# Reordering the last part of an attention and mixture-of-experts block on one core

**Profiler page.** The page is one execution under the profiler, slowest core; times in us unless marked ns, Lnnn a source line. Parts: engine busy times, 40 slices in busy tenths (PEclk is TensorE's granted clock), DMA queues, the critical chain, the costliest instruction groups (busy, mean ns, idle before and its releaser), DMA issues.

```text
span 869.7 us, 10573 instructions
## 1 busy us (share of the span) xinstructions
PE 775.3 (89%) x3606; PEld 353.7 (41%) x3606; DVE 539.6 (62%) x801; ACT 415.9 (48%) x760; POOL 194.2 (22%) x338
## 2 busy tenths in 40 slices
PE   4979999999997997998998799989999289989994
PEld 3522334234232332343234234246446164448883
DVE  3488884875878877777786887703382003452664
ACT  2627787787764773765575476851210022122000
POOL 3330123123123122013102201001017740000454
PEclk9969999999998998999799899988999579999998
DMA  6671233434415323411530521050003633000010
GB/s 196 179 201 47 65 110 127 95 108 148 105 53 151 75 56 116 104 38 49 134 73 1 154 68 35 2 194 2 0 10 118 218 132 109 1 0 2 25 41 33
DMA packets 51573, 73.33 MB, mean 84 GB/s; under 512 B 7232, under 2 KB 42560, under 8 KB 51520
## 3 DMA queue, kind: packets, MB, share of 16 engines
q1 hardware_dynamic: 47936, 63.93, 26.4%
q0 software_dynamic: 3072, 8.46, 2.7%
q10 hardware_dynamic: 512, 0.26, 0.1%
HBM read 45.04 MB, written 27.33 MB: 83 GB/s over the span
## 4 chain that ended last, share of the span: by engine, by line
PE 67%; DVE 14%; ACT 6%; issue 5%; DMA 2%; POOL 2%; SPq 1%; ACTq 0%; DVEq 0%; POOLq 0%
PE ps L1330 32%; PE ps L1448 11%; PE ps L1468 10%; PE ps L1420 9%; DVE negm L1006 5%; PE ps L1325 2%; DVE qk L931 2%; ACT hS L791 2%; ACT rows L718 1%; DMA w<-scrk 1%; DVE bst L910 1%; PE ps L1436 1%; PE ps L1428 1%; DVE qk L970 1%; ACT oT L698 1%
## 5 line engine op out<-in xcount | busy, mean ns | idle before, releaser
L1006 DVE TENSOR_REDUCE negm<-ps 128x2 f32<-128x1024 f32 x256 | 302.1, 1222 | 52.1 <-PE ps L1420 47.1
L791 ACT ACTIVATE hS<-ps 128x512 f32<-128x512 f32 x512 | 274.9, 599 | 107.5 <-PE ps L1468 105.7
L1420 PE MATMUL ps<-w 96*128 96x512 bf16 x512 | 163.1, 402 | 18.5 <-DVE hS L1025 11.3
L1468 PE MATMUL ps<-w 98*128 98x512 bf16 x512 | 165.9, 395 | 4.0 <-ACT hS L791 3.0
L1448 PE MATMUL ps<-hS,mix 128*17 128x512 f32 x1024 | 139.9, 619 | 0.2
L1468 PEld LDWEIGHTS ps<-w 98*128 98x128 bf16 x512 | 40.8, 99 | 161.7 <-ACT hS L791 83.6
L1197 DVE SCALAR_TENSOR_TENSOR ctxs<-qk,ps 128x512 f32<-128x512 f32 x32 | 22.0, 688 | 96.1 <-ACT qk L825 94.9
L1420 PEld LDWEIGHTS ps<-w 96*128 96x128 bf16 x512 | 49.1, 101 | 79.7 <-DVE negm L1006 17.0
L825 ACT ACTIVATE qk<-ps 128x512 f32<-128x512 f32 x32 | 19.1, 597 | 96.2 <-PE ps L1330 87.9
L1330 PE MATMUL ps<-w,hS 128*128 x256 | 55.4, 379 | 0.0
L1330 PE MATMUL ps<-fout,hS 128*128 128x256 f32 x128 | 36.2, 427 | 19.5 <-issue 19.4
(11 more groups left out here) (208 smaller groups left out, 907.2 us busy)
## 6 DMA issues: line engine op xcount, KB each, us to landing
w<-scrq SPq DMA_DIRECT2D x32, 384.0 KB, 4.1
scrq<-mix SPq DMA_DIRECT2D x16, 384.0 KB, 3.3
scrk<-mix SPq DMA_DIRECT2D x24, 256.0 KB, 2.2
scrq<-mix SPq DMA_DIRECT2D x24, 256.0 KB, 2.7
w<-scrk SPq DMA_DIRECT2D x32, 192.0 KB, 4.6
w<-scrk SPq DMA_DIRECT2D x32, 128.0 KB, 4.5
w<-in_L_ffn_W_experts_dram SPq DMA_DIRECT2D x8, 512.0 KB, 8.1
mix<-scrf SPq DMA_DIRECT2D x4, 528.0 KB
```

The costliest lines, as they stand in the source:

```text
L791: nc.scalar.activation(prob[:, kt % PROB_SLOTS, s % HG, :], slot_bank(("unit", u)), ACT.Exp, scale=SC).then_inc(s_exp, 1)
L1006: V.tensor_reduce(negm[:, gi % 2, 2 * t2:2 * t2 + 2, h], ps[:, bank:bank + 2, :], AX.X, ALU.max, negate=True).then_inc(s_re, 1)
L1420: last = MM(ps[:, bank + t, :], qs[0:STK, g, h, tt * P:(tt + 1) * P], ks[0:STK, g, h, :], start=True, stop=True)
L1468: MM(take(("unit", u)), ks[:, g, h, kt * P:(kt + 1) * P], qs[:, g, h, :], start=True, stop=True).then_inc(s_sT, 1)
```

**Old kernel.**

- median of three runs: 869.47 us
- profiled execution, its own time: 871.39 us
- span in the profile: 869.7 us
- PE busy: 775.3 us (89%)
- DVE busy: 539.6 us (62%)
- ACT busy: 415.9 us (48%)
- POOL busy: 194.2 us (22%)
- granted TensorE clock, mean: 0.939

**Computes.**

```python
x = x + tanh(g_xattn) * cross_attention(layernorm(x), ctx)       # 16 heads
src = layernorm(x)
y = rmsnorm(src + self_attention(src) @ Wo) * norm1_w            # flat: 2048 tokens
shared = swiglu(y @ W_shared_in) @ W_shared_out                  # 256 -> 2*512 -> 256
g = argmax(softmax(y @ Wg_gate + group_bias))                    # 2 groups of 4 experts
p = softmax(where(in_group(g), y @ We_gate + expert_bias, -inf)) * g_prob
w = the top 2 of p, zero elsewhere
h = swiglu(y @ W1_shared)
routed = sum over the 8 experts of (h @ W2_experts[e]) * w[:, e]
out = rmsnorm(y + shared + routed) * norm2_w
x = x + tanh(g_ffn) * out
```

**Modification.** The order of the last part becomes one list, `LAST`, that TensorE, ScalarE and the bank assignment all follow. Turns and routers stand between net tiles; the shared outputs of blocks 2 and 3 stand among the turns of the sorted rows and the routed nets; the turn of the next sorted block comes after six of eight routed tiles. GpSimd stores the x1 rows after the shared outputs of blocks 0 and 1, not ahead of all shared outputs. The first base tile goes ahead of the borders, with its squares summed after them. At the end, tile 14 is finished and stored ahead of the last tile's base and scale. VectorE adds the shared outputs at one place, after the last but one gate.

```diff
+    LAST = [("turn", 0), ("nets", 0, 0, 2), ("fa",), ("turn", 1), ("nets", 0, 2, 4), ("fo",), ("router", 0), ("turn", 2),
+            ("nets", 0, 4, 6), ("router", 1), ("nets", 0, 6, NETT), ("router", 2), ("turn", 3), ("nets", 1, 0, 2),
+            ("router", 3), ("nets", 1, 2, NETT), ("nets", 2, 0, 4), ("totals",),
+            ("nets", 2, 4, NETT), ("places",), ("nets", 3, 0, NETT), ("fout", 0), ("fout", 1), ("sorted", 0),
+            ("fout", 2), ("routed", 0, 0, 6), ("sorted", 1), ("routed", 0, 6, NETT), ("fout", 3)]
+    for b_ in range(1, B):
+        if b_ + 1 < B:
+            LAST += [("routed", b_, 0, 6), ("sorted", b_ + 1), ("routed", b_, 6, NETT)]
+        else:
+            LAST += [("routed", b_, 0, NETT)]
+    LAST += [("base", 0), ("borders",)] + [("base", t_) for t_ in range(1, NT)]
...
@@ GpSimd
-            for t in range(NT):
-                spread(scrx, t, xin[t // TT][:, t % TT, :], s_scx)
-            for j in range(NT // 2):
-                b, h = divmod(j, TT // 2)
-                pool.wait_ge(s_ea, end_emptied(f"fout{b}", h)[1])
-                for t in range(2):
-                    spread(scrs, 2 * j + t, held[:, j % NSTAGE, t * D:(t + 1) * D], s_scs[j % NSTAGE])
+            for b in range(B):
+                for j in range(b * TT // 2, (b + 1) * TT // 2):
+                    pool.wait_ge(s_ea, end_emptied(f"fout{b}", j % (TT // 2))[1])
+                    for t in range(2):
+                        spread(scrs, 2 * j + t, held[:, j % NSTAGE, t * D:(t + 1) * D], s_scs[j % NSTAGE])
+                if b == 1:
+                    for t in range(NT):
+                        spread(scrx, t, xin[t // TT][:, t % TT, :], s_scx)
...
-            for t in range(NT + 1):
-                if t < NT:
-                    result_scale(t)
-                if t:
-                    pool.wait_ge(s_fin, t)
-                    pool.indirect_dma_start(outs, ...)
+            for t in range(NT):
+                if t == NT - 1:
+                    store(t - 1)
+                result_scale(t)
+                if 0 < t < NT - 1:
+                    store(t - 1)
+            store(NT - 1)
...
@@ VectorE
-            for b in range(B - 1):
-                route_logits(b)
             gate(0)
+            gate(1)
...
             statistics(B - 1, "y", src[B - 1])
-            gate(1)
+            route_logits(0)
             gate(2)
+            route_logits(1)
             norm_y(B - 1)
             gate(3)
+            route_logits(2)
+            gate(4)
             route_logits(B - 1)
             route_shift()
-            gate(4)
+            gate(5)
             route_group()
-            gate(5)
-            for d in range(1, EPG):
-                route_rank(d)
+            route_rank(1)
             gate(6)
+            route_rank(2)
+            route_rank(3)
             route_weights()
+            gate(7)
             classes()
-            gate(7)
             lanes()
+            gate(8)
             run_numbers()
-            gate(8)
             gate(9)
...
-                if k_ >= 28:
-                    add_shared(k_ - 28)
+                if k_ == 2 * B * HT - 2:
+                    for b in range(B):
+                        add_shared(b)
             settle()
             dve.wait_ge(s_run, 1)
+            base(0)
             for j in range(len(BORDERS) // 2):
                 border(j)
-            for t in range(NT):
+            squares(0)
+            for t in range(1, NT):
+                if t == NT - 1:
+                    finish(t - 1)
                 base(t)
-                if t:
+                squares(t)
+                if t < NT - 1:
                     finish(t - 1)
             finish(NT - 1)
...
@@ TensorE: nets
-                    if t == 0 and name == "routed":
-                        end_empty(EAT[f"sorted{b}", CT - 1])
+                    if t == 0:
+                        end_empty(EAT[f"sorted{b}" if name == "routed" else f"turn{b}", CT - 1])
```

More of the change, by code:

```diff
@@ new lines, in flamingo_block @@
+    for b_ in range(1, B):
[4 more added lines that the diff above has]
+    LAST += [("base", 0), ("borders",)] + [("base", t_) for t_ in range(1, NT)]
+    for name_, *at_ in LAST:
+        if name_ in ("turn", "sorted"):
+            take_end(f"{name_}{at_[0]}", range(CT), "A")
+        elif name_ == "router":
+            take_end(f"router{at_[0]}", range(1), "V")
+        elif name_ in ("nets", "routed"):
+            take_end(f"{name_}{at_[0]}", range(at_[1], at_[2]), "V")
+        elif name_ == "fa":
+            take_end("fa", range(CT), "A")
+        elif name_ == "fo":
+            take_end("fo", range(TT // 2), "V")
+        elif name_ in ("totals", "places"):
+            take_end(name_, range(1), "V")
+        elif name_ == "fout":
+            take_end(f"fout{at_[0]}", range(TT // 2), "A")
+        elif name_ == "borders":
+            take_end("borders", range(len(BORDERS) // 2), "V")
+        else:
+            take_end("base", at_, "V")
@@ L677, in _, with store @@
             outs = out.rearrange("b l c -> (b l) c")
-            for t in range(NT + 1):
-                if t < NT:
-                    result_scale(t)
-                if t:
-                    pool.wait_ge(s_fin, t)
-                    pool.indirect_dma_start(outs, bass.IndirectOffsetOnAxis(ap=tok[:, t - 1:t], axis=0),
-                                            ostage[:, (t - 1) % 8, :], None).then_inc(s_st[(t - 1) % 8], 16)
+            def store(t):
+                pool.wait_ge(s_fin, t + 1)
+                pool.indirect_dma_start(outs, bass.IndirectOffsetOnAxis(ap=tok[:, t:t + 1], axis=0),
+                                        ostage[:, t % 8, :], None).then_inc(s_st[t % 8], 16)
+            for t in range(NT):
[5 more added lines that the diff above has]
+            store(NT - 1)
             for a in range(8):
@@ L825, in tanh, with held_shared @@
                 nc.scalar.activation(th[k % 4], end_full(f"{name}{b}", 2 * p), ACT.Tanh, scale=0.5).then_inc(s_th, 1)
-            for b in range(B - 1):
[L828 to L847, removed]
+            def held_shared(b):
+                for h in range(TT // 2):
+                    j = b * TT // 2 + h
+                    if j >= NSTAGE:
+                        act.wait_ge(s_scs[j % NSTAGE], 32 * (j // NSTAGE))
+                    nc.scalar.activation(held[:, j % NSTAGE, :], end_full(f"fout{b}", h), ACT.Copy).then_inc(s_ea, 1)
+            for name, *at in LAST:
+                if name in ("turn", "sorted"):
+                    end_turn(name, *at)
+                elif name in ("nets", "routed"):
+                    for p in range(HT):
+                        if at[1] <= 2 * p < at[2]:
+                            tanh((B * (name == "routed") + at[0]) * HT + p, name, at[0], p)
+                    if (name, at[0]) == ("nets", 1) and at[2] == NETT:
+                        act.wait_ge(s_zr, 1)
+                        nc.scalar.activation(ez[:], zr[:], ACT.Exp).then_inc(s_ez, 1)
+                elif name == "fa":
+                    for c in range(CT):
+                        nc.scalar.activation(nT[:, c, :], end_full("fa", c), ACT.Copy).then_inc(s_ea, 1)
+                elif name == "fout":
+                    held_shared(*at)
             act.wait_ge(s_run, 1)
@@ L1224, in base, with squares @@
                 end_settle("base", t)
+            def squares(t):
+                y = srows[:, t, 0:D]
                 mark(V.tensor_tensor_reduce(out=tmp[:, 0:D], in0=y, in1=y, scale=1.0, scalar=0.0, op0=ALU.mult, op1=ALU.add,
@@ L1530, in nets @@
                     o = end_take(f"{name}{b}", t)
-                    if t == 0 and name == "routed":
-                        end_empty(EAT[f"sorted{b}", CT - 1])
+                    if t == 0:
+                        end_empty(EAT[f"sorted{b}" if name == "routed" else f"turn{b}", CT - 1])
                     product(o, [(fin[:, int(name == "routed"), c, f:f + P], xT[b][:, c, :]) for c in range(CT)]).then_inc(s_ef, 1)
             HALF = NT * NCLS // 2
-            pe.wait_ge(s_wl, 16 * N_LATE)
@@ L1537, in _ @@
[L1537 to L1564, removed]
@@ L1565, in _, with self_turn, self_output_end @@
-            product(o[:, 0:NT * NCLS + NCLS], [(before_[:], oh[:])] + [(totb[:, i], upto[:, i]) for i in range(2)]).then_inc(s_ef, 1)
-            nets(3, range(NETT))
-            for b in range(B):
+            def self_turn():
+                pe.wait_ge(s_sa, B)
+                for c in range(CT):
+                    turn(end_take("fa", c), sa[(B - 1) % 2], c).then_inc(s_ef, 1)
+            def self_output_end():
+                for h in range(TT // 2):
+                    o = end_take("fo", h)
+                    if h == 0:
+                        end_empty(EAT["fa", CT - 1])
+                    row_tile(o, h, nT, fo, CT).then_inc(s_ef, 1)
@@ new lines, in totals, with places @@
+            def totals():
+                o = end_take("totals", 0)
```

(51 more changed lines are left out.)

**Estimate beforehand.** The prediction took the kernel's end to be bound by TensorE's single stream and its gaps: 869.5 - 14 + 2 - 3.5 - 4 - 2.5 - 1 = 846.5 us. It predicted 846 us, range 830 to 862.

**Outcome.** New time over old: 0.9699, so faster.

The changed kernel takes 843.87 us (median of four runs, 842.85 to 844.53) against 869.58 us (median of four): the ratio is 0.9699 with a 95% interval of 0.9659 to 0.9738. The profiled executions are 869.7 and 841.0 us long, 28.7 us apart.

| stretch of TensorE's stream | before, us | after, us | difference |
|---|---|---|---|
| start to the first turn of the last part | 575.9 | 571.4 | -4.4 |
| first turn to first shared output | 83.7 | 73.9 | -9.8 |
| first shared output to the end of the routed nets | 118.5 | 100.6 | -18.0 |
| wait ahead of borders and base | 2.5 | 4.4 | +1.9 |
| borders and base | 76.2 | 77.9 | +1.7 |

What follows compares the result with a forecast made beforehand.

Steps and rivals of the forecast that it cites:

- the loads that the prediction suspected: At the shared outputs: a guess that TensorE lacked instructions behind the traffic of the sorted-row and x1-row loads.
- a little over half of the loss at the shared outputs: Shared outputs, 670 to 700 us: of 24 us lost by TensorE, 14 us were expected to go.
- met at the same place as before: Shared outputs: the first burst of loads was still expected to meet TensorE at the same place; no separate size given.
- The wait for the first sorted rows: Before the first sorted turn: two blocks of shared outputs barely cover scatter and load, so TensorE may wait, plus 2 us.
- The gain at the turns of the sorted rows: Sorted turns: each costs TensorE about 0.9 us for ScalarE's copy; four times, 3.5 us expected gain.
- The gain at the early turns and routers: Start of the last part: ScalarE's copies, 1.09 us for each first block, lie on the chain; 4 us expected gain.
- the first base tile would cover the 2.52 us wait: Ahead of borders and base: the first base tile covers the wait for border copies, counted as 2.5 us gained.
- The gain of 1 us from finishing tile 14 early: Tail: finishing tile 14 ahead of base tile 15 takes two passes of about 0.5 us out, 1 us gained.
- The feared other side: Sorted nets: the starved stretch moves there, lasts as long, after a wait for sorted rows; near 882 us, slower 0.04.

**Why the prediction was right on the time, and where its steps were wrong.**

**The main cause.** The kernel gained 25.7 us (869.58 to 843.87). In the traces 18.0 us of it lie between the first shared output and the last routed net, and 9.8 us in the early part of the reordered stretch; 3.6 us were given back around the base tiles. The largest single piece, 13.9 us (the shared outputs took 55.6 us of TensorE's stream and now take 41.7), is a crawl of TensorE that became shorter: in the kernel before, TensorE ran only 15 matmul records from 671.3 to 699.7 us, where such records otherwise take 0.22 us. The crawl comes from GpSimd's indirect stores, not from the loads that the prediction suspected. While GpSimd issues them back to back, one every 1.27 us, TensorE runs at full speed for a while and then crawls, with gaps for which the profile shows no releaser, until GpSimd pauses. In nine recoveries over the eight kernels profiled full speed came back 2.5 to 5.2 us after a pause began, and in a tenth 1.3 us after it. The change puts the sixteen x1 stores behind those of two blocks of shared outputs, which GpSimd has to wait for; so a pause of 3.5 us falls at 656.8 us, just as TensorE begins to crawl. Such pauses come about because TensorE is late, so that they go with the recoveries is no proof; runs that change only GpSimd are. In the kernel before, with only the x1 stores moved back, the crawl lasted 3.9 us instead of 28.4 (the time was then lost elsewhere, to a wait of 23.75 us: 874.21 us, ratio 1.0047, 1.0011 to 1.0083). In the changed kernel, with them moved forward again, it lasted 25 us instead of 3. And there is a single added wait: a pause of 4.98 us amid the x1 stores of the changed kernel, with the same stores, loads and orders, took the remaining 10 us crawl away and gave 833.06 us, ratio 0.9557 (0.9486 to 0.9627), where the changed kernel has 0.9699 (0.9659 to 0.9738).

**That a little over half of the loss at the shared outputs would go, 14 us, was right in size (13.9 us) and wrong in its reason, so the size was luck.** The prediction guessed at a lack of instructions behind the traffic of the loads of the sorted rows and the x1 rows. It also reckoned 0.26 us for a record at full speed, a mean that holds some at a lower clock; by 0.22 us the 15 records are 3.3 us of work, and 25 us were lost, not 24. With all loads held back until the shared outputs were done, TensorE still crawled, from 667 to 696 us, with the DMA engines 29% busy, and the kernel took 878.87 us. With the x1 stores put first again in the changed kernel, the crawl was 25 us long and the kernel took 855.57 us (0.9858, 0.9793 to 0.9923). Its remark that TensorE would be met at the same place as before came true (after 50 records of shared outputs, 53 before), but not because of the loads: with them held back the crawl began after 51.

The pages of the Trainium skill bear on this at one point: "Runtime: NRT & Kernel Launch", section "Instruction fetch mechanics", says that each engine takes its instructions in blocks of 16 KiB (256 instructions) by a DMA queue of its own, the next block while it runs the current one, with the cost mostly hidden. The trace agrees on the blocks (30 packets and 0.49 MB on queue 8 of the profile's page, for 7,212 matmuls and weight loads of TensorE), and the first crawl begins at nearly the same count in all eight kernels, after 49 to 53 records of shared outputs. It also begins at nearly the same time after GpSimd's first store, 21.7 to 23.1 us, so count and time can't be told apart. And no packet of queue 8 stands between 648 and 704 us in the kernel before, and full speed came back at 699.7 us, ahead of it. So what GpSimd's stores hold up, and why TensorE runs at full speed for only so long, stays open; that a break in the stores shortens or prevents the crawl is what the runs show.

**The wait for the first sorted rows, plus 2 us, did not happen.** The first sorted turn stands right behind the second block of shared outputs (661.83 us) with no wait; the crawl had made TensorE 3 us later. In the kernel with the loads held back the first sorted turn ran 4.7 us after the first load was issued (712.66 to 717.32 us). By that, as an estimate, the rows were there at 660.2 us in the changed kernel (load issued at 655.51), and TensorE without a crawl, there at 659.3 us, would have waited about 1 us.

**The gain at the turns of the sorted rows, 3.5 us, held (4.1 us).** The four waits of 0.8 to 0.9 us for ScalarE's copies of turned blocks are gone from the timeline, and each turn costs the stream 0.9 us where it cost 1.9 to 2.0.

**The gain at the early turns and routers, 4 us, was mis-sized: it measured 9.8 us.** The prediction counted only the waits for ScalarE's copies, and the idle time that went measured 2.7 us. It missed that TensorE's granted clock was 0.59 and 0.72 from 580 to 600 us in the kernel before, between its levels of 1.2 GHz (0.50) and 2.4 GHz (1.00), after a stretch of short turns and routers with waits between. Router matmuls took up to 3.56 us for 16 where they take 1.85 us at full clock, and the first eight records of the nets 5.31 us instead of 3.60. With net tiles between them the clock stayed at 1.00. So 7.1 of the 9.8 us are shorter busy time. With this early part alone the kernel took 859.83 us, ratio 0.9879 (0.9816 to 0.9942).

**That the first base tile would cover the 2.52 us wait and gain that much had the wrong sign.** The wait for the border copies went, but the base tile needs VectorE's last gate (its last step on the routed nets), and the change puts all four additions of the shared outputs, 4.62 us, ahead of that gate. TensorE waited 4.44 us, and its first base tile ran for 5.40 us at a clock that had sunk (0.83 from 750 to 760 us). With one addition behind each of the last four gates instead, the wait was 2.02 us and the tile 3.72 us: the place of the additions, which the prediction overlooked, is worth 4.1 us of trace, though its kernel, 843.01 us, isn't told from the changed one by time.

**The gain of 1 us from finishing tile 14 early did not come either.** From the last matmul to the issue end of the last store it takes 5.5 us, as before (5.6). In the chain that ended last of the changed kernel the last tile's scale now waits for GpSimd, which has two stores to issue first:

```profile
827.82 1.29 POOL out_dram L691
829.12 0.30 issue
829.42 0.96 POOL out_dram L691
830.38 0.07 issue
830.45 0.20 POOL rs L684
830.65 0.07 issue
830.73 0.57 POOL rs L685
```

So two passes left VectorE's tail and two stores entered GpSimd's. **The total is right in part by luck.** The terms summed to a gain of 23.0 us, and the traces show 24.3 us without attention (the medians 25.7). An early gain 5.8 us larger than thought, 0.6 us more at the sorted turns and the 2 us wait that did not come stood against 7.0 us of small gains that turned out otherwise (3.6 us lost around base in place of 2.5 us gained, and 0.9 us of the tail).

**The feared other side** was a crawl as long as before that moves into the nets of the sorted rows, near 882 us. A second crawl did come, during the last block of shared outputs, but lasted 10 us: GpSimd had to pause at 693.0 us because TensorE's own outputs, which it stores, were late.

**What to carry to other kernels.**

Where TensorE runs slowly with no releaser in the profile, look at what GpSimd does beside it: a long series of indirect stores without a pause is a suspect, and one wait that splits the series in two (here 4.98 us of pause, some 10 us gained) both tests and mends it. In these traces an unbroken series of 17 to 20 us did no harm, and every one of the crawls began 21.7 to 26.8 us into a series. Put heavy tiles between strings of small transposes and narrow matmuls, so that the clock is kept as well as the waits hidden. Before a tile is moved ahead to cover a wait, read what it needs itself and what else the change puts ahead of that.

**What the runs showed of the hardware that was not expected.**

- An unbroken series of indirect stores of one tile each, issued by GpSimd every 1.27 us at about 105 GB/s and 29% busy DMA engines, brought TensorE down to four matmul records in 10 us (680 to 690 us, in the kernel with the loads held back); the same stores did nothing to it during their first 21.7 us.
- In ten pauses of 3.5 to 9.2 us in these stores full speed came back 2.5 to 5.2 us after the pause began (1.3 us in one of them); in one of 1.74 us it did not.
- Gaps between TensorE's instructions in the crawl come in steps of about 0.7 us (0.81, 1.51, 2.22, 2.91 us ahead of a matmul).
- The granted clock fell to 0.50 within the crawl, and then costs extra: 24 records took 7.30 us behind the second crawl, against 5.3 us at full clock (7.07 us for 32).
